# Zero rows of the experts' lists laid earlier and longer, eleven shared tiles first, second attention's first queries stored ahead of the key load

## The chip, the cores and the metric

One core of one Trainium2 chip runs the whole program in one launch. The metric is device time in microseconds (us), the median of the runs. The engines are TensorE (PE, with its weight loads PEld), VectorE (DVE), ScalarE (ACT), GpSimd (POOL) and SyncE (SP). SP computes nothing here; it issues nearly all DMAs of the main path.

## The reference, cut to what matters

`x` is 16 batches of 100 rows of 256 values; the context is 16 batches of 361 rows.

```python
x = x + tanh(g_xattn[0]) * attention0(layernorm(x), ctx, ctx, mask)      # 16 heads of 16
x = x + tanh(g_ffn[0]) * ffn0(layernorm(x))                              # below
x = x + tanh(g_xattn[1]) * attention1(layernorm(x), ctx)
x = x + tanh(g_ffn[1]) * ffn1(layernorm(x))                              # top-1 of 8 LoRA experts

# ffn0: T = 1600 rows, E = 8 experts, top 2
scores = sigmoid(x @ W_gate_router)
_, sel = top_k(scores + expert_bias, 2)
shared = silu(x @ Wg_s) * (x @ Wu_s) @ Wd_s
out = shared.at[tok].add(w[:, None] * expert[sel](x[tok]))
```

## The kernel before

Four stages follow each other: attention 0, feed-forward 0, attention 1, feed-forward 1. Each engine has its own instruction list, written out by hand; semaphores tie them together. There is no planner. What a function does on one engine stands in that engine's block, so that `items`, `attn` or `step` exists five times.

**Feed-forward 0** (`items`, one definition each for ACT, DVE and PE) works through `NI` = 48 tiles: 16 shared tiles, one per batch of 100 rows, and `NT` = 32 routed tiles of `TM` = 128 rows. `NSH` = 10 shared tiles come first, then the 32 routed ones, then the last six shared ones. The loops are software pipelined: in turn n, PE does the up projection of tile n+1 (`up`, L2300 for a shared tile, `split_mm`, L1873, for a routed one), turns the hidden rows of tile n (`turn_hidden`, L2315) and does the down projection of tile n-1 (`down`, L2329).

The routed tiles read rows in the order of the experts. That order is made in DRAM: `scr_x` has for each expert a region of 1728 rows of 1 KB. `scatter(j)` on POOL (L805) writes the normalized rows of the pair j of batches, by four indirect DMAs, to the places that `posi` names. The places come from counts: `route_part` on DVE, `count_pair` on PE, `place_pair` and `position_part` on DVE. Pairs 0 to 6 are routed during attention 0; pair 7, the last one, is routed while the first shared tiles run. Its `route_part`s stand in DVE's turns 2 and 3, its `count_pair` and `count_all` in PE's turn 4, `place_pair` in DVE's turn 5, `tile_table` in turn 6 and `tile_rows` in turn 7. An expert's list is then filled up with one tile of zero rows. For that `tile_table` (L1391 to L1404) clears `yt[0]`, copies the total count of each expert to `tot` and writes `pad_row`, the first row behind each list. `zero_fill` on SP (L602, L604) waits for it, loads eight row numbers one after the other and issues eight DMAs of 128 rows.

After the zero rows SP waits for the table, for all scatters (`s_scat`) and for all zero rows (`s_zero`), in this order, and then loads the first routed tiles with `rows_load` (L609, L611). PE waits for the first of them in `turn_rows` (L2289), at the end of the last shared tile of the first run. Ahead of `zero_fill`, SP waits for the end of attention 0 and issues two context loads for attention 1 (L369).

**Between feed-forward 0 and attention 1** POOL gathers the routed results (`gather`, L709) for two batches' worth of rows at a time, DVE adds them (`combine`, L1705), and the layer norm of the first pair follows. In the head of `attn(1)` SP issues, in this order: `k_store(0)` (three DMAs of the key parts to DRAM, L392), `k_load(0)` (six DMAs back in another layout, L406), `ctx_load(2)` (L369), `pair_store(0)` (six DMAs of the query parts, L425), `pair_stored(0)` (a wait for their landing), four `q_load`s (L412), `k_store(1)`, `k_load(1)`, `pair_store(1)`, `k_store(2)` and `max_load(0)` (L496). PE's first scores (L2007) need the loaded keys and queries; its first transposed scores (L2030) need the maxima that `max_load(0)` brings.

All transfers that SP issues go through one queue (q1 of the page). The DMA section of the page counts 16 engines behind it.

Of the kernel before, what the change touches and what calls it, by code (L numbers as in the profile page):

```python
# [37 lines left out]
NSH = 10  # L38
# [31 lines left out]
def build(nc, io, out):  # L70
    ctx = ExitStack()
    with ctx:
# [264 lines left out]
        NTAB = 14  # L337
# [24 lines left out]
        def _(sp):  # L362
# [158 lines left out]
            def attn(l):  # L521
# [45 lines left out]
                if l == 0:  # L567
# [8 lines left out]
                if l == 0:  # L576
                    q_store(l, 2)
# [20 lines left out]
            def zero_fill():  # L598

                sp.wait_ge(s0["tab"], START + 3)  # L600
                for e in range(E):
                    r = nc.values_load(pad_row[0:1, e:e + 1], engines=(mybir.EngineType.SP,), min_val=0, max_val=E * REGION - TM,  # L602
                                       skip_runtime_bounds_check_because=COUNTED_ROWS)
                    sp.dma_start(scr_x[bass.ds(r, TM)], yt[0][:, :]).then_inc(s_zero, 16)  # L604
# [35 lines left out]
        def _(pool):  # L640
# [71 lines left out]
            def attn(l):  # L712
# [30 lines left out]
                else:  # L743
# [10 lines left out]
                    k3(l, 0)  # L754
                    gather(4)
                    split_pair(0)
# [63 lines left out]
        def _(act):  # L820
# [177 lines left out]
            def attn(l):  # L998
# [18 lines left out]
                if l == 1:  # L1017
                    pair_first(0, 7)
                    act.wait_ge(s_vones, NKEPT + 2)
                    v_copy(l, 0, 0, 0)  # L1020
                    pair_second(0)
                    v_copy(l, 0, 0, 1)
# [111 lines left out]
            def items(a, b):  # L1134
# [3 lines left out]
                for n in range(a - 1, b + 1):  # L1138
# [17 lines left out]
                    if n == NI - 6:  # L1156
                        scale_q(1)
                    if n == NI - 4:
                        split_first(1)
                        ctx_high(1, 1, 1, IB)  # L1160
# [48 lines left out]
        def _(dve):  # L1209
# [132 lines left out]
            def place_pair(j):  # L1342

                b0, b1 = 2 * j, 2 * j + 2
                dve.wait_ge(s0["cnt"], START + j + 1)
# [42 lines left out]
            def tile_table():  # L1388

                t = s0["tab"]  # L1390
                nc.vector.memset(yt[0][:, :], 0.0)  # L1391
                dve.wait_ge(s0["cnt"], START + NPAIR + 1)
                nc.vector.tensor_copy(tot[:, :], ps[0:S, 6, 0:E]).then_inc(t, 1)
                dve.wait_ge(t, START + 2)
                nc.vector.tensor_tensor(pad_row[:, :], tot[0:1, :], regions[0:1, :], ALU.add).then_inc(t, 1)
                nc.vector.tensor_tensor(more[:, :, :], bc(tot[:, :].unsqueeze(2), [S, E, NSTEP]),
                                        bc(constant("step").unsqueeze(1), [S, E, NSTEP]), ALU.is_gt).then_inc(t, 1)
                dve.wait_ge(t, START + 4)
                nc.vector.reduce_sum(tiles[:, :], more[:, :, :], axis=AX.X).then_inc(t, 1)
                dve.wait_ge(t, START + 5)  # L1400
                nc.vector.tensor_tensor(mine[:, :, :], bc(tiles[:, :].unsqueeze(1), [S, E, E]),
                                        constant("upto").rearrange("s (e f) -> s e f", f=E), ALU.mult).then_inc(t, 1)
                dve.wait_ge(t, START + 6)
                nc.vector.reduce_sum(upto[:, :], mine[:, :, :], axis=AX.X).then_inc(t, 1)  # L1404

            def tile_rows():

                t = s0["tab"]
                dve.wait_ge(t, START + 7)
# [3 lines left out]
                dve.wait_ge(t, START + 8)  # L1413
                nc.vector.reduce_sum(ei[:, :], past[:, :, :], axis=AX.X).then_inc(t, 1)
                nc.vector.tensor_tensor(starts[:, :, :], past[:, :, :], done, ALU.mult).then_inc(t, 1)
                dve.wait_ge(t, START + 10)
                nc.vector.reduce_max(cx[:, :], starts[:, :, :], axis=AX.X).then_inc(t, 1)
                dve.wait_ge(t, START + 11)
                nc.vector.scalar_tensor_tensor(row[:, :], cx[:, :], -float(TM), constant("slot")[0:1, :], ALU.mult, ALU.add).then_inc(t, 1)
                dve.wait_ge(t, START + 12)  # L1420
                nc.vector.scalar_tensor_tensor(row[:, :], ei[:, :], float(REGION), row[:, :], ALU.mult, ALU.add).then_inc(t, 1)
                nc.vector.tensor_scalar(expert[:, :], ei[:, :], float(E - 1), None, ALU.min)
                dve.wait_ge(t, START + 13)
                nc.vector.scalar_tensor_tensor(x_row[:, :], ei[:, :], float(E), row[:, :], ALU.is_lt, ALU.mult).then_inc(t, 1)

            def result_rows():

                r, base = s0["rt"], routed(NPAIR)
                dve.wait_ge(s0["tab"], START + 7)
# [140 lines left out]
            def last_step0(b):  # L1570
# [47 lines left out]
            def attn(l):  # L1618
# [15 lines left out]
                else:  # L1634
# [3 lines left out]
                    ctx_low(1, 0, 0)  # L1638
                    combine(2)
                    pair_rest(0, 7)  # L1640
# [49 lines left out]
                else:  # L1690
                    for j in range(3, NFIRST):
# [86 lines left out]
            def items(a, b):  # L1778
                for n in range(a - 1, b + 1):
# [6 lines left out]
                    if n == NSH - 1 and b == NSH:  # L1786
                        low_piece(NPIECES - 1)
# [6 lines left out]
                    if n == 2:  # L1794
                        for k in range(6):
                            route_part(NPAIR - 1, k)
                    if n == 3:
                        for k in range(6, 11):
                            route_part(NPAIR - 1, k)
                        dve.wait_ge(s0["rt"], START + route_base(NPAIR - 1) + 9)  # L1800
# [694 lines left out]
```

## Time and profile before

| | us |
|---|---|
| median of 3 runs | 889.56 (889.07 to 893.3) |
| profiled execution, whole | 894.05 |
| its span, first to last instruction | 892.1 |
| mean granted clock of TensorE | 0.947 of full speed |

| engine | busy us | share | instructions |
|---|---|---|---|
| PE | 786.3 | 88% | 7990 |
| DVE | 585.9 | 66% | 1772 |
| ACT | 470.2 | 53% | 1004 |
| POOL | 225.0 | 25% | 213 |

The stages lie at 0 to about 346 us (attention 0), 346 to 473 us (feed-forward 0), 473 to about 765 us (attention 1) and from there to the end (feed-forward 1). A busy share is a mean over stages with different limits; how long a queue or an engine waits at a stage's border is read from the timeline and from the chain that ended last.

### The profile page before, as it was taken

What the parts mean: (1) busy time and instruction counts of PE and PEld (TensorE: products, weight loads), DVE (VectorE), ACT (ScalarE), POOL (GpSimd) and SP (SyncE); (2) the same over time, 40 slices, a digit from 0 to 9 for tenths busy, and PEclk for the clock granted to TensorE, in tenths of its full rate; (3) what the DMA queues carried; (4) which work ended last, traced back from release to release, by engine and by line L of the source; (5) the groups of instructions that cost most, each with busy time, mean ns of one, the idle gap of its engine ahead of it and who ended that gap; (6) DMA issues with size and microseconds to landing.
All of it is one profiled execution on the core that took longest, in us unless ns stands there. A gap on an engine that the chain in (4) does not pass through costs nothing.

```text
span 892.1 us, 22242 instructions
## 1 busy us (share of the span) xinstructions
PE 786.3 (88%) x7990; PEld 611.5 (69%) x7990; DVE 585.9 (66%) x1772; ACT 470.2 (53%) x1004; POOL 225.0 (25%) x213
## 2 busy tenths in 40 slices
PE   5568999999999887789997569999999998878996
PEld 3346777777777664479985347677777776567996
DVE  4867777787777655754536478788788777463332
ACT  2425566556655455336653146566666564635453
POOL 2536222243432327100016244224212111000000
PEclk9889999999999998989999769999999999879999
DMA  6966877786986922223327767886978884000001
GB/s 187 238 142 160 176 155 164 164 183 147 186 177 132 221 73 71 66 79 119 124 72 216 165 130 148 198 173 156 201 157 171 172 175 83 2 1 1 18 19 37
DMA packets 150649, 117.28 MB, mean 131 GB/s; under 512 B 80956, under 2 KB 142120, under 8 KB 150536
## 3 DMA queue, kind: packets, MB, share of 16 engines
q1 hardware_dynamic: 143472, 105.71, 53.6%
q0 software_dynamic: 4096, 6.57, 2.6%
q10 hardware_dynamic: 2976, 3.61, 1.4%
q8 instruction: 64, 1.05, 0.5%
q14 instruction: 41, 0.34, 0.1%
HBM read 77.84 MB, written 37.76 MB: 130 GB/s over the span
## 4 chain that ended last, share of the span: by engine, by line
PE 66%; DVE 10%; DMA 8%; issue 5%; SPq 5%; ACT 4%; POOL 2%; DVEq 0%; ACTq 0%; POOLq 0%
PE ps L1873 19%; PE ps L2007 8%; PE ps L1981 8%; PE ps L2030 6%; PE ps L2040 6%; PE ps L2026 3%; PE ps L2064 3%; DMA cT<-in_ctxT 2%; DVE mx L1506 2%; PE ps L2300 2%; ACT prob L941 2%; DMA scr_q<-qp 1%; PE ps L2329 1%; DMA QS<-scr_q 1%; PE ps L2050 1%
## 5 line engine op out<-in xcount | busy, mean ns | idle before, releaser
L941 ACT ACTIVATE prob<-ps 128x400 f32<-128x400 f32 (+1 forms) x384 | 182.6, 500 | 94.3 <-PE ps L2030 87.8
L2007 PE MATMUL ps<-KS,QS 96*100 96x361 bf16 x512 | 166.9, 341 | 26.4 <-DMA QS<-scr_q 10.8
L1502 DVE CUSTOM_DVE_ANT_0 ps<-ps,biasq 100x361 f32<-100x361 f32 x256 | 135.8, 542 | 55.3 <-PE ps L2007 51.8
L1506 DVE TENSOR_REDUCE mx<-ps 100x1 f32<-100x361 f32 x256 | 126.9, 527 | 49.7 <-PE ps L2007 48.7
L2030 PEld LDWEIGHTS ps<-QS,KS 98*128 98x128 bf16 x1536 | 110.0, 101 | 53.7 <-issue 9.3
L2030 PE MATMUL ps<-QS,KS 98*128 98x100 bf16 x1536 | 134.7, 211 | 9.8 <-DMA QS<-mp 5.2
L1981 PE MATMUL ps<-cT,wk 128*128 128x361 f32 x256 | 100.3, 502 | 12.9 <-DMA ident<-in_ident 9.5
L2007 PEld LDWEIGHTS ps<-KS,QS 96*100 96x100 bf16 x512 | 64.4, 127 | 62.9 <-DVE mx L1502 16.9
L682 POOL TENSOR_TENSOR kp<-kr,kp 128x722 bf16<-128x722 f32 x32 | 48.4, 1514 | 150.5 <-ACT kp L912 150.5
L2040 PE MATMUL ps<-prob,V 128*17 128x100 f32 (+1 forms) x3072 | 82.5, 257 | 0.2 <-ACT xT L851 0.2
L2040 PEld LDWEIGHTS ps<-prob,V 128*17 128x17 f32 (+1 forms) x3072 | 67.0, 100 | 13.7 <-issue 10.5
L907 ACT ACTIVATE kp<-ps,bk 128x361 bf16<-128x361 f32 x64 | 35.3, 553 | 63.2 <-PE ps L1981 52.1
L1981 PEld LDWEIGHTS ps<-cT,wk 128*128 128x128 f32 x256 | 48.0, 204 | 29.9 <-DMA ident<-in_ident 9.5
L2026 PE MATMUL ps<-biasT,ident_bf 128*128 128x400 bf16 (+1 forms) x192 | 64.9, 338 | 1.3 <-ACT prob L941 1.0
L1873 PE MATMUL ps<-wvh,cTh 128*128 128x256 f32 x192 | 60.4, 314 | 2.2 <-DVE cTl L1479 1.5
L709 POOL DMA_INDIRECT yg<-scr_y,yposi x32 | 33.9, 1059 | 100.2 <-DMA scr_y<-yt 92.0
L1873 PE MATMUL ps<-wvl,cTh 128*128 128x256 f32 x192 | 54.3, 283 | 0.0
L1873 PE MATMUL ps<-wvh,cTl 128*128 128x256 f32 x192 | 54.2, 282 | 0.0
L1740 DVE TENSOR_TENSOR hlo<-hh,hhi 128x400 fp32r<-128x400 f32 x32 | 18.3, 576 | 53.9 <-ACT hhi L1188 53.7
L1487 DVE SCALAR_TENSOR_TENSOR kr<-ps,bk,kp 128x361 f32<-128x361 f32 x64 | 37.5, 590 | 16.5 <-ACT kp L907 16.5
L1750 DVE TENSOR_TENSOR hx<-ps,sg 128x192 f32<-128x192 f32 (+1 forms) x48 | 17.1, 357 | 45.9 <-ACT sg L1106 43.0
L805 POOL DMA_INDIRECT scr_x<-xn,posi x32 | 36.1, 1128 | 27.7 <-DVE posi L1361 19.3
(226 smaller groups left out, 1631.7 us busy)
## 6 DMA issues: line engine op xcount, KB each, us to landing
scr_k<-kp SPq DMA_DIRECT2D x96, 180.5 KB, 5.0
KS<-scr_k SPq DMA_DIRECT2D x64, 270.8 KB, 3.8
cT<-in_ctxT SPq DMA_DIRECT2D x32, 361.0 KB, 5.0
KS<-scr_k SPq DMA_DIRECT2D x64, 180.5 KB, 4.1
QS<-scr_q SPq DMA_DIRECT2D x64, 150.0 KB, 4.2
KS<-scr_k SPq DMA_DIRECT2D x64, 90.2 KB, 4.2
scr_q<-qp SPq DMA_DIRECT2D x24, 200.0 KB, 2.7
scr_q<-qp SPq DMA_DIRECT2D x48, 100.0 KB, 5.2
```

Source lines behind the costliest of these rows:

```text
L682: nc.gpsimd.tensor_tensor(kp[:, 2, :, :], kr[:, :, :], kp[:, 1, :, :], ALU.subtract).then_inc(a["k3"], 1)
L805: nc.gpsimd.indirect_dma_start(scr_x, bass.IndirectOffsetOnAxis(posi[:, c, b:b + 1], 0), normalized(b), None).then_inc(s_scat, 16)
L941: nc.scalar.activation(prob[0:KROWS[t], t, hg, :], ps[0:KROWS[t], c % 2, 0:HQ * S], ACT.Exp).then_inc(a["exp"], 1)
L1487: nc.vector.scalar_tensor_tensor(kr[:, m, :], ps[:, 4 + m, 0:S2], bk[l][:, m:m + 1], kp[:, 0, m, :], ALU.add, ALU.subtract).then_inc(a["k_ ...
L1502: nc.vector.tensor_tensor_reduce(ps[0:S, banks[h % len(banks)], 0:S2], ps[0:S, banks[h % len(banks)], 0:S2], biasq[p][:, :], 1.0, -3.0e38, ...
L1506: nc.vector.reduce_max(mx[:, h:h + 1], ps[0:S, banks[h % len(banks)], 0:S2], axis=AX.X).then_inc(a["max"], 1)
L1873: x = mm(dst, w_parts[wp], x_parts[xp], start=first and j == 0, stop=last and j == 2)
L1981: x = mm(ps[:, 4 + m, 0:S2], w_attn[l]["k"][:, k, m * P:(m + 1) * P], cT[p][:, k, 0:S2], start=k == 0, stop=k == KT - 1)
L2007: mm(ps[0:S, banks[h % len(banks)], 0:S2], QS[p][0:SROWS, h, :], KS[p][0:SROWS, h * S2:(h + 1) * S2], start=True, stop=True).then_inc(a["s ...
L2026: mm(dst, ident_bf[0:rows, :], bc(biasT[p][0:rows, t, :].unsqueeze(1), [rows, HQ, S]), start=True, stop=False)
L2030: x = mm(ps[:, c % 2, j * S:(j + 1) * S], KS[p][:, h * S2 + t * P:h * S2 + (t + 1) * P], QS[p][:, h, :], start=l == 1, stop=l == 1 or j == ...
L2040: x = mm(ps[32 * j:32 * j + HD + 1, 6, hg * S:(hg + 1) * S], V1[p][0:KROWS[t], t, HQ * hg + j, :], prob[0:KROWS[t], t, hg, j * S:(j + 1) * ...
```

## The change

- `zero_fill` no longer waits for the last pair's counts. `pad_row` is now made from the totals without pair 7, at the end of attention 0. The totals without the last pair come from a new `sum_up(NPAIR - 2)` on DVE and a new call of `count_all` on PE. As pair 7 may add up to 200 rows to a list, 200 + 128 = 328 zero rows are laid per expert instead of 128. The source is `yt[0]`, partitions 0 to 81, each read four times (82 * 4 = 328).
- The rows of pair 7 must come on top of the zero rows: `scatter(NPAIR - 1)` on POOL now waits for all eight zero transfers.
- The routing of pair 7, the table and the later `low_piece`s stand one turn earlier; `low_piece(11)` joins 9 and 10, one in each of the turns 7 to 9.
- `NSH` is 11: eleven shared tiles run first and five last. `scale_q`, `split_first`, `ctx_high`, `wv_low` and `combine(1)` in the last turns stand earlier.
- In the head of `attn(1)` SP issues `pair_store(0)` ahead of `k_load(0)`, the first two `q_load`s ahead of `ctx_load(2)`, and `max_load(0)` ahead of `k_store(2)`. PE projects the first queries ahead of all values; DVE's `pair_rest(0)` comes ahead of `combine(2)`; POOL's `split_pair(0)` ahead of `gather(4)`; ACT's `pair_second(0)` ahead of both value copies.

```diff
-NSH = 10
+NSH = 11
...
+        ZROWS = 2 * S + TM
+        ZPART = 82
...
                 k_store(l, 0, 0, l * IB)
                 if l == 0:
                     q_store(l, 0, (0, 1))
+                else:
+                    pair_store(0)
                 for half in range(2):
                     k_load(l, 0, 0, l * IB, half, True)
...
                 if l == 1:
+                    pair_stored(0)
+                    for half in range(2):
+                        q_load(l, 0, 0, half)
                     ctx_load(l, 2, 0, False)
-                    pair_store(0)
-                    pair_stored(0)
-                    for p in range(2):
-                        for half in range(2):
-                            q_load(l, p, p, half)
+                    for half in range(2):
+                        q_load(l, 1, 1, half)
...
+                if l == 1:
+                    max_load(l, 0, 0)
                 k_store(l, 2, 0, 1 + l * IB)
-                max_load(l, 0, 0)
...
                 for e in range(E):
-                    sp.dma_start(scr_x[bass.ds(r, TM)], yt[0][:, :]).then_inc(s_zero, 16)
+                    sp.dma_start(scr_x[bass.ds(r, ZROWS)].rearrange("(p j) d -> p j d", p=ZPART),
+                                 bc(yt[0][0:ZPART, :].unsqueeze(1), [ZPART, ZROWS // ZPART, D])).then_inc(s_zero, 16)
...
             def scatter(j):
...
+                if j == NPAIR - 1:
+                    pool.wait_ge(s_zero, 16 * (1 + E))
...
-                low_piece(1)
+                route(NPAIR - 2)
+                sum_up(NPAIR - 2)
                 add_attention(0, b - 1)
                 stats(F0, b - 1, sa[0]["x"], b)
-                route(NPAIR - 2)
+                low_piece(1)
                 low_piece(2)
                 place_pair(NPAIR - 2)
                 positions(NPAIR - 2)
+                dve.wait_ge(s0["cnt"], START + NPAIR)
+                nc.vector.tensor_tensor(pad_row[:, :], ps[0:1, COUNT_BANK[NPAIR - 2], 0:E], regions[0:1, :], ALU.add).then_inc(s0["tab"], 1)
+
+            def sum_up(j):
+
+                dve.wait_ge(s0["rt"], START + route_base(j) + 9)
+                nc.vector.tensor_tensor(everyone[:, :], before[:, 1, :], wsel[:, 2 * j + 1, :], ALU.add).then_inc(s0["tab"], 1)
...
-                    if n == 2:
+                    if n == 1:
                         for k in range(6):
                             route_part(NPAIR - 1, k)
-                    if n == 3:
+                    if n == 2:
                         for k in range(6, 11):
                             route_part(NPAIR - 1, k)
...
+                        sum_up(NPAIR - 1)
+                    if n == 3:
+                        low_piece(8)
                     if n == 4:
-                        low_piece(8)
-                    if n == 5:
                         place_pair(NPAIR - 1)
                         positions(NPAIR - 1)
+                    if n == 5:
+                        tile_table()
                     if n == 6:
-                        tile_table()
-                    if n == 7:
                         tile_rows()
-                    if n == 8:
-                        low_piece(9)
-                        low_piece(10)
+                    if 7 <= n < 10:
+                        low_piece(n + 2)
...
                     if n == NI - 2:
                         combine(0)
-                    if n == NI - 1:
                         combine(1)
...
-                    if n == 4:
+                    if n == 3:
                         pe.wait_ge(s0["sc"], START + NPAIR)
                         count_pair(NPAIR - 1)
-                        count_all()
+                        count_all(6, 4)
```

## Rows read from the trace of the kernel before

**Rows 1.** The page: the span and its instructions.

```profile
span 892.1 us, 22242 instructions
```

**Rows 2.** Windows: stretch, length, busy us of PE, PEld, DVE, ACT, POOL; clock, DMA share, GB/s.

```profile
380.70:388.00 7.30, 7.19 (x22) 5.65 (x23) 1.93 (x5) 1.16 (x4) 0.00 (x0) 0.53 0.22 65
...
472.90:501.30 28.40, 15.26 (x58) 11.30 (x58) 13.20 (x27) 7.71 (x14) 13.85 (x14) 0.80 0.84 220
501.30:519.96 18.66, 11.88 (x45) 7.36 (x46) 12.67 (x31) 4.15 (x7) 4.09 (x5) 0.77 0.96 186
```

**Rows 3.** Timeline of PE: start, us, instruction, idle time before it.

```profile
368.14 1.46 PE L2300 MATMUL ps<-Wgu,xT 128*100 128x384 f32 x4
...
370.48 1.46 PE L2300 MATMUL ps<-Wgu,xT 128*100 128x384 f32 x4
...
373.66 0.38 PE L2315 MATMUL ps<-ident,hx 100*96 100x100 f32 x2 [0.69 <-DVE hx L1750]
380.70 1.45 PE L2289 MATMUL ps<-ident,xg 128*128 128x128 f32 x4 [6.66 <-DMA xg<-scr_x]
...
490.38 3.03 PE L1927 MATMUL ps<-xT,wq 128*128 128x200 f32 x8 [0.59 <-ACT xT L851]
```

**Rows 4.** Timeline of SP: its context loads, then the eight zero transfers.

```profile
347.04 1.26 SPq L369 DMA_DIRECT2D cT<-in_ctxT  x2
...
370.05 6.64 SPq L604 DMA_DIRECT2D scr_x<-yt  x8
```

**Rows 5.** The chain that ended last: three transfers, start of issue and us.

```profile
376.35 1.68 DMA scr_x<-yt
...
514.19 5.72 DMA QS<-mp
...
617.31 1.95 DMA QS<-mp
```

**Rows 6.** Timeline of POOL: first and last of the last pair's four scatters; their landing.

```profile
367.67 1.07 POOL L805 DMA_INDIRECT scr_x<-xn,posi  x1 [11.41 <-DVE posi L1361]
...
371.64 0.99 POOL L805 DMA_INDIRECT scr_x<-xn,posi  x1 [0.30 <-issue]
...
DMA to landing us min/median/max: 2.7/2.8/3.0
```

**Rows 7.** Timeline of DVE: the last operation of the table.

```profile
373.16 0.18 DVE L1424 SCALAR_TENSOR_TENSOR x_row<-ei,row 1x32 int32<-1x32 f32 x1
```

**Rows 8.** Narrow windows over transfers; last two columns: DMA share, GB/s.

```profile
747.25:747.50 0.25, 0.25 (x5) 0.25 (x4) 0.00 (x0) 0.00 (x0) 0.25 (x1) 1.00 1.56 416
760.10:760.20 0.10, 0.10 (x8) 0.00 (x0) 0.00 (x0) 0.00 (x0) 0.00 (x0) 1.00 0.16 32
376.40:376.80 0.40, 0.00 (x0) 0.00 (x0) 0.40 (x1) 0.00 (x0) 0.00 (x0) 1.00 0.89 312
890.00:890.80 0.80, 0.00 (x0) 0.00 (x0) 0.00 (x0) 0.00 (x0) 0.00 (x0) 0.50 0.66 218
```

**Rows 9.** Waits of PE, 470 to 535 us: in total, times, longest.

```profile
PE ps L2007 <- DMA QS<-scr_q: 7.9, 1, 7.9
PE ps L2030 <- DMA QS<-mp: 5.2, 1, 5.2
```

**Rows 10.** Timeline of SP in the head of attention 1.

```profile
477.32 4.43 SPq L392 DMA_DIRECT2D scr_k<-kp  x3
485.79 2.64 SPq L406 DMA_DIRECT2D KS<-scr_k  x6
...
489.20 3.57 SPq L425 DMA_DIRECT2D scr_q<-qp  x6
498.50 2.08 SPq L412 DMA_DIRECT2D QS<-scr_q  x4
```

**Rows 11.** Timeline of POOL: last issue of the second gather; landing of gathers, 460 to 530.

```profile
468.63 1.01 POOL L709 DMA_INDIRECT yg<-scr_y,yposi  x1 [0.30 <-issue]
...
DMA to landing us min/median/max: 2.8/3.1/7.5
```

More of the change, by code:

```diff
@@ L601, in zero_fill @@
                 for e in range(E):
-                    r = nc.values_load(pad_row[0:1, e:e + 1], engines=(mybir.EngineType.SP,), min_val=0, max_val=E * REGION - TM,
+                    r = nc.values_load(pad_row[0:1, e:e + 1], engines=(mybir.EngineType.SP,), min_val=0, max_val=E * REGION - ZROWS,
                                        skip_runtime_bounds_check_because=COUNTED_ROWS)
-                    sp.dma_start(scr_x[bass.ds(r, TM)], yt[0][:, :]).then_inc(s_zero, 16)
+                    sp.dma_start(scr_x[bass.ds(r, ZROWS)].rearrange("(p j) d -> p j d", p=ZPART),
+                                 bc(yt[0][0:ZPART, :].unsqueeze(1), [ZPART, ZROWS // ZPART, D])).then_inc(s_zero, 16)
             def rows_load(i):
@@ L754, in attn @@
                     k3(l, 0)
+                    split_pair(0)
                     gather(4)
-                    split_pair(0)
                     norm_pair(Q1, 1)
@@ L1019, in attn @@
                     act.wait_ge(s_vones, NKEPT + 2)
-                    v_copy(l, 0, 0, 0)
                     pair_second(0)
-                    v_copy(l, 0, 0, 1)
+                    for part in range(2):
+                        v_copy(l, 0, 0, part)
                 for m in range(KT):
@@ L1155, in items @@
                         high_piece(NFIRST + n)
-                    if n == NI - 6:
+                    if n == NI - 9:
                         scale_q(1)
-                    if n == NI - 4:
+                    if n == NI - 7:
                         split_first(1)
@@ L1638, in attn @@
                     ctx_low(1, 0, 0)
+                    pair_rest(0, 7)
                     combine(2)
-                    pair_rest(0, 7)
                     combine(3)
@@ L1690, in attn @@
                 else:
+                    nc.vector.memset(yt[0][:, :], 0.0).then_inc(s0["tab"], 1)
                     for j in range(3, NFIRST):
@@ L1816, in items @@
                         shares()
-                    if n == NI - 3:
+                    if n == NI - 5:
                         wv_low(1)
@@ L1918, in count_pair, with count_all @@
                 mm(dst, ones[:, 0:S], before[:, :, :], start=False, stop=True).then_inc(s0["cnt"], 1)
+            def count_all(bank, ready):
+                pe.wait_ge(s0["tab"], START + ready)
+                mm(ps[:, bank, 0:E], ones[:, :], everyone[:, :], start=True, stop=True).then_inc(s0["cnt"], 1)
             def project_pair(j, bank):
@@ L2130, in step @@
                         pe.wait_ge(sq[j % 2]["rest1"], START + KT * JQ + j // 2 + 1)
+                if l == 0 and not has_b:
+                    count_pair(NPAIR - 3)
                 weigh(l, b, u, 0)
@@ L2137, in step @@
                     next_score(10 + t)
-                if l == 0 and not has_b:
-                    count_pair(NPAIR - 3)
                 if not has_b and l == 1:
@@ L2194, in attn @@
                     norm_pair(Q1, 0)
-                    values(0, 0, range(1))
                     pe.wait_ge(s_wq[l], 1)
                     project_pair(0, 7)
-                    values(0, 0, range(1, NKT))
+                    values(0, 0, range(NKT))
                     keys(1, 1, l * IB)
@@ L2244, in attn @@
                     count_pair(NPAIR - 2)
+                    count_all(COUNT_BANK[NPAIR - 2], 1)
                 turn_o(l, B - 1, B - 1)
@@ L2269, in _ @@
             attn(0)
-            def count_all():
-                pe.wait_ge(s0["tab"], START + 1)
-                mm(ps[:, 6, 0:E], ones[:, :], everyone[:, :], start=True, stop=True).then_inc(s0["cnt"], 1)
             def expert_of(n):
@@ L2365, in _ @@
             pe.wait_ge(s0["rt"], START + route_base(NPAIR - 2) + 10)
+            pe.wait_ge(s0["tab"], START + 2)
             items(0, NSH)
```

34 lines of the change are left out of this document (15 added, 19 removed).

## The prediction

> **What bounds the kernel now.** I read the page first: TensorE is busy for 88% of the span of 892.1 us [rows 1] and holds the largest part of the chain that ended last. So a change pays only where TensorE stands still or runs at its lower clock. The windows by stage come next [rows 2]. From 380.7 to 388.0 us, after a wait, TensorE works nearly all the time, at a granted clock of 0.53, about the lower of its two levels (1.2 of 2.4 GHz); from 472.9 to 520.0 it works for 27.1 of 47.1 us. The change goes at these stretches and at the wait ahead of the first.
>
> The timeline of PE shows the last shared tile's hidden rows turned at 373.66, then 6.66 us of nothing until the first routed rows arrive at 380.70 [rows 3]. SP explains the wait: it issues eight zero transfers from 370.05 on for 6.64 us [rows 4], and the last of them lands 1.68 us after 376.35, at 378.03 [rows 5]. From there to the first routed matmul is 380.70 - 378.03 = 2.67 us. The table was done at 373.34 [rows 7], and the last scatter, issued at 371.64, landed about 2.8 us later, at 374.4 [rows 6]. So the zero rows end last, by 3.6 us. In the head of attention 1 there are two waits, 7.9 us for the first queries and 5.2 us for the maxima [rows 9].
>
> **Part 1: the zero rows.** They leave the path that they were on, but pair 7's scatters now wait for them. All hangs on when 8 * 328 rows of 1 KB, 2.69 MB, have landed; before it was 8 * 128, 1.05 MB.
>
> *Start.* At the end of attention 0 DVE gets two small operations more in front of its last sums (`sum_up`, `pad_row`), like the one of 0.18 us in [rows 7]: 0.35 us. SP issues its two context loads from 347.04 for 1.26 us [rows 4], so from 347.4 to 348.7. Then come the zero transfers, 6.64 / 8 = 0.83 us apart, behind 739 KB of context in the same queue. At the 312 GB/s of a window over one 128-row transfer [rows 8] these take 2.4 us. I let the zero data begin at 351.9.
>
> *Rate.* This is the term that decides. Four windows [rows 8] show transfers. One of 128 rows: share 0.89 of the 16 engines, 312 GB/s. The output store, 100 rows of four times 1 KB, undisturbed: share 0.66, 218 GB/s, and never near the other's. The maxima, whose target has two rows: share 0.16, 32 GB/s. (Packets overlap a little on an engine, so that a share can lie somewhat over the engines in use; the window at 747.25 even shows 1.56.) If the rows of a transfer were dealt out as evenly as can be, 100 rows would make 15 portions of at most seven, and a share like that of 128 rows. It is 0.66, near 10/16, and 10 is the largest number up to 16 that divides 100. 16 divides 128, and 2 divides 2. One reading fits all three: a transfer runs on as many engines as the largest number up to 16 that divides its rows. The new transfers have 82 rows (of four times 1 KB), and 82 = 2 * 41. That gives **two engines**.
>
> Per engine the output store moves 218 / 10 = 21.8 GB/s, the 128-row one 312 / 16 = 19.5. I take 21.8, since it has the same shape as the new transfer: 43.6 GB/s, and 2.69 MB / 43.6 = 61.6 us. The fastest window of the four has 416 GB/s, 26 per engine: 51.7 us. At 17 GB/s per engine, an estimate of the output store's mean with its slow first half (218 GB/s in its second half, some 130 before it), it would be 79 us.
>
> The Trainium skill, page "DMA: Bandwidth & Descriptors", section "Why a DMA increments its semaphore by 16 and not by 1", has the same rule: the engines are the largest k up to 16 that divides the slowest dimension on both sides, 10 for 100 partitions. The trace agrees, with its share of 0.66; 82 is in no run here. The same page's "Where 436 GB/s comes from" gives 16 ports 435 GB/s, 27.2 each; an estimate by it is 2.69 MB / 54.4 = 49.4 us. The trace's 21.8 per engine is lower, and by the page my forecast would be 12 us less.
>
> *End.* 351.9 + 61.6 = 413.5. The rest is a chain of known steps. The last pair's four scatters are 371.64 - 367.67 = 3.97 us from first to last issue, and the last lands 2.8 us later [rows 6]; then SP and the first row load as before, 2.67 us. 413.5 + 3.97 + 2.8 + 2.67 = 422.9 against 380.70: **+42.2 us**. Queued behind the waiting scatter on POOL is only attention 1's work, which is far from due; on SP the row loads, and behind these all tiles. TensorE waits from about 376 to 423. Its clock at the restart stays as in [rows 2], 0.53 for some 7 us, so nothing comes back there.
>
> **Part 2: routing one turn earlier, eleven shared tiles first.** A shared tile's turn is 370.48 - 368.14 = 2.34 us [rows 3]. Routing pair 7 and the table end some 2.3 us earlier; with the zero rows last, that is worth nothing. It would cost nothing either: DVE has idle time between its turns. The eleventh tile fills 2.34 us of a wait and is taken off the five last ones. Whether that comes back depends on the gathers. The second one's last issue is at 468.63 and lands 2.8 to 3.1 us later, at about 471.6 [rows 11]. `combine(1)` now stands ahead of the sum on which TensorE's first key projection waits, and it waits for that landing, by then due 2.34 us too early. I take **-0.5 us** of the 2.34, with 0 and 2.34 as the ends.
>
> **Part 3: the head of attention 1.** SP now issues the six query stores behind the third key store, from 477.32 + 4.43 = 481.8, while it used to wait for the key store to land. The key load's issues follow from 485.79 to 488.43 as before [rows 10], and the stores have landed by then or shortly after. The first query load is issued at about 488.7 instead of 498.50 [rows 10]. It lies behind the key load's data, and I give it until 494.5. TensorE's own work before the first score, the second pair's projection, ended at 490.38 + 3.03 = 493.4 before [rows 3], so this is its floor. First scores at 494.5 instead of 501.30: -6.8 of the 7.9 us. The maxima's load goes ahead of the third key store and so has less in front of it. It took 5.72 us; a later one of the same kind, with less in the queue, takes 1.95 [rows 5]. The six stores of pair 1 and the second key load still lie ahead of it, so I take somewhat less than half of the difference, -1.7. Together **-8.5 us**. The ends: -2, if the same bytes in another order only move the wait (the queue moves 220 and 186 GB/s in these two stretches, [rows 2]), and -13.1, the two waits whole. `combine(2)` behind `pair_rest(0)` and `gather(4)` behind `split_pair(0)` fill time in which DVE and POOL wait. Later steps of attention 1 are held by TensorE, so what is gained here stays.
>
> **The sum.** +42.2 - 0.5 - 8.5 = +33.2 us. The profiled execution took 894.05 us (span 892.1 and 1.95 around it) and would take 927.3. The median of the runs, 889.56, is 4.5 below it: **923 us**.
>
> **Rivals.**
>
> *A: the zero transfers spread over ten engines or more.* For it: the destination is one contiguous piece, which could be cut in another way than by its source's 82 rows. Against it: the output store's 0.66, with 100 rows on the SBUF side. Then 2.69 MB at 218 GB/s or more last 12.3 us, to 364.2, and pair 7's scatters can start at 367.67 - 2.34 = 365.3 as if nothing were there. They have landed by 372.1, the first row load by 374.7. TensorE turns the eleventh tile's hidden rows at about 375.7 (373.66 + 2.34, less 0.3 for the table's smaller delay) and goes on at once: 380.70 - 375.7 = -5.0. With no long stand the clock stays up, and 7.3 us at 0.53 become 3.9: -3.4. With -0.5 and -8.5: -17.4, **872 us**. The point from which it turns: a landing 17.4 - 3.4 = 14 us later, at about 379, takes all gain away; that is 2.69 MB in 27 us, 99 GB/s, five engines.
>
> *B: two engines, and the head of attention 1 gives nothing.* For it: the same bytes pass the same queue, and it is full (share 0.96 in the stretch before the first transposed scores, [rows 2]). Against it: shares of the queue are far lower while PE waits for the queries, since the queue then waits for a landing. +42.2 - 0.5 - 2 = +39.7: **929 us**.
>
> *C: two engines, at the fastest window's 26 GB/s each.* Two engines alone have the memory to themselves. Against it: the output store had it to itself too. 61.6 - 51.7 = 9.9 less: **913 us**.
>
> **How the numbers follow.** Two engines as forecast 0.56, B 0.14, C 0.16, A 0.12, and 0.02 for the rest (a few engines, near no change). The range is the two-engine cases: from 905 (C, with all of part 3's upper end) to 940 (79 us for the zero rows less a part of it), which leaves out A and the tails. Faster by over 0.5% (what a measurement here can just tell from no change, 4.4 us): 0.12. Within: 0.01. Slower: 0.87.
>
> **What would show it.** Right: SP issues the zero transfers at about 349 to 356; DMA shares of some 0.13 to 0.2 at 40 to 50 GB/s from 352 to past 400; POOL's last four scatters near 414; PE idle by some 45 us ahead of L2289; the wait for QS<-scr_q in the head of attention 1 down to 1 or 2 us. Wrong: zero data over before 366 at over 200 GB/s and PE's wait at L2289 near nothing (A); a rate per engine well off 21.8 GB/s moves the time by 2.8 us for each GB/s; scores that start no earlier than 24 us after the last shared tile (B).

## The result and the profile after

The changed kernel takes 918.96 us (median of 10 runs, 913.71 to 924.76), the kernel before 890.29 us beside it (10 runs, 889.04 to 897.22). The ratio is 1.031, 95% interval 1.0277 to 1.0343: slower, by 28.7 us. The forecast was 923 us, 905 to 940. The profiled execution took 920.67 us.

The page of the kernel after: span, and four lines of the 40 slices (digits are tenths; each slice is 23 us).

```profile
span 918.4 us, 22247 instructions
...
PE   5479999999999889008999569999999999878996
...
PEclk9789999999999999657999979999999999779998
DMA  6966877778788532112332987888986885000001
GB/s 202 226 173 143 165 165 167 148 181 179 156 172 181 110 99 78 48 46 86 112 121 70 243 173 177 166 178 169 188 182 140 182 172 106 2 1 1 19 18 36
```

Two slices of PE are 0; over them the granted clock falls to 0.6 and 0.5 of full speed, 0.5 being the lower of its two levels, and the DMA line shows one tenth at 48 and 46 GB/s. The timeline of SP says what is under way there:

```profile
342.78 1.26 SPq L371 DMA_DIRECT2D cT<-in_ctxT  x2
345.04 46.45 SPq L610 DMA_DIRECT2D scr_x<-yt  x8
412.09 10.77 SPq L618 DMA_DIRECT2D xg<-scr_x  x7
```

A window over that time (stretch, length, busy us of PE, PEld, DVE, ACT, POOL; clock, share, GB/s), the chain that ended last, and PE's first routed rows:

```profile
352.00:400.00 48.00, 17.26 (x79) 10.87 (x77) 15.47 (x45) 8.03 (x20) 0.00 (x0) 0.71 0.14 48
```

```profile
385.70 18.13 DMA scr_x<-yt
403.85 0.04 POOLq L811
404.72 1.07 POOL scr_x L814
...
408.69 2.68 DMA scr_x<-xn,posi
...
412.95 2.09 DMA xg<-scr_x
```

```profile
414.24 0.66 PE L2301 MATMUL ps<-ident,xg 128*128 128x128 f32 x2 [44.98 <-DMA xg<-scr_x]
```

A share of 0.14 is about 2 of 16 engines, at 48 / 2 = 24 GB/s each. The zero rows land at 385.70 + 18.13 = 403.83, POOL's four scatters and the row load follow one behind the other, and TensorE has stood for 45 us; before, its wait was 6.66 us [rows 3].

Where the time went, by milestones read from the PE timelines of both kernels (us from the span's start):

| | first routed rows | last shared down ends | first key projection | first transposed score | span |
|---|---|---|---|---|---|
| before | 380.70 | 472.89 | 473.37 | 519.96 | 892.1 |
| after | 414.24 | 505.14 | 508.24 | 548.70 | 918.4 |
| difference of the stretch | +33.5 | -1.3 | +2.6 | -6.1 | -2.4 |

The sum is +26.3 us (spans; the whole executions differ by 26.6).

PE's waits from 330 to 600 us in the kernel after (in total, times, longest):

```profile
PE ps L2301 <- DMA xg<-scr_x: 45.2, 2, 45.0
PE ps L2024 <- DMA QS<-scr_q: 5.1, 1, 5.1
PE ps L1998 <- issue: 3.1, 1, 3.1
PE ps L1998 <- DMA cT<-in_ctxT: 3.0, 2, 2.0
...
PE ps L2047 <- DMA QS<-mp: 1.4, 1, 1.4
```

Against [rows 9] the queries' wait fell from 7.9 to 5.1 and the maxima's from 5.2 to 1.4, but a wait of 3.1 ahead of the first key projection and waits for a context piece are new.

### The profile page after: what moved, and what is told of

Read it like the earlier page. It is cut to its first block, busy times and chain, and to the rows that moved or that the text cites. A ratio compares the mean times of both kernels' runs of the same rounds, so it can differ in the third digit from the quotient of the medians.

```text
span 918.4 us, 22247 instructions
## 1 busy us (share of the span) xinstructions
PE 782.9 (85%) x7992; PEld 608.9 (66%) x7992; DVE 582.2 (63%) x1773; ACT 469.4 (51%) x1004; POOL 223.1 (24%) x213
## 4 chain that ended last, share of the span: by engine, by line
PE 61%; DVE 10%; DMA 10%; SPq 8%; issue 5%; ACT 4%; POOL 1%; DVEq 0%; ACTq 0%; POOLq 0%
PE ps L1885 19%; PE ps L1998 8%; PE ps L2024 7%; PE ps L2047 5%; PE ps L2057 5%; SPq L610 4%; PE ps L2043 3%; PE ps L2081 2%; DMA cT<-in_ctxT 2%; DMA QS<-scr_q 2%; DVE mx L1513 2%; DMA scr_x<-yt 2%; ACT prob L950 2%; DMA scr_q<-qp 2%; DVE ps L1509 1%
## 5 line engine op out<-in xcount | busy, mean ns | idle before, releaser
L716 POOL DMA_INDIRECT yg<-scr_y,yposi x32 | 33.2, 1038 | 97.8 <-DMA scr_y<-yt 89.6
L2301 PE MATMUL ps<-ident,xg 128*128 128x128 f32 x64 | 13.0, 286 | 45.2 <-DMA xg<-scr_x 45.2
```

## Experiments

They ran in three groups, each beside runs of the kernel before, whose medians there were 902.1, 898.5 and 894.1 us. So times are compared by their ratio to before. "112 * 3" is the changed kernel with its zero rows laid in another shape.

### The shape of the zero transfers

**112 * 3 rows.** Same change, same place, the rows rounded up to 336 (the regions 8 rows longer), so that 112 partitions of the source carry three rows each.

```diff
-REGION = B * S + TM
+REGION = B * S + TM + 8
...
-        ZROWS = 2 * S + TM
-        ZPART = 82
+        ZROWS = 2 * S + TM + 8
+        ZPART = 112
```

> The changed kernel with 336 zero rows per expert, laid as 112 rows of three times 1 KB, and 8 rows more in each expert's region; all else as in the changed kernel. Theory (a transfer runs on as many engines as the largest number up to 16 that divides its rows): 16 engines, 2.75 MB at some 310 GB/s, zero rows landed before 366 us, TensorE's wait at the first routed rows 0 to 2 us instead of 45, its clock up there, 870 to 876 us. Rival (the 2.6 times larger amount, the step-0 source or the wait put ahead of the last scatters costs the time, whatever the shape): 905 to 920 us. Rival (the pipeline's wait is hidden again, but the head of attention 1 gives nothing): 878 to 884 us.

Measured: 875.8 us (4 runs), ratio 0.974, interval 0.9688 to 0.9798. A window over its zero transfers, and PE at the first routed rows:

```profile
346.00:355.00 9.00, 8.96 (x51) 6.14 (x50) 4.92 (x23) 8.05 (x16) 3.59 (x2) 1.00 0.88 275
```

```profile
369.14 0.39 PE L2301 MATMUL ps<-ident,xg 128*128 128x128 f32 x2
369.91 0.44 PE L2301 MATMUL ps<-ident,xg 128*128 128x128 f32 x2 [0.38 <-DMA xg<-scr_x]
```

275 GB/s in place of 48, the wait is gone, the rows are there 45.1 us earlier than in the kernel after, and the span is 45.5 us shorter (872.9). With the shape of these transfers alone altered, the change is faster than the kernel before: its whole loss hangs on this shape.

**8 * 41, 4 * 82 and 41 * 8 rows.** The 328 rows of the change, only `ZPART` altered.

```diff
-        ZPART = 82
+        ZPART = 8        # and, in the two others, 4 and 41
```

> The changed kernel with the same 328 zero rows per expert laid as 8 rows of 41 times 1 KB, so the same bytes and destination. Theory (divisor): 8 engines at 24 GB/s each, 192 GB/s, 14 us, landed at 362 to 367 us, about as without a wait: 872 to 880 us. Rival (the source's partitions matter, and fewer of them are slower): slower than the changed kernel, over 920 us. Rival (bytes or the wait itself): 915 to 922 us.

> The same 328 zero rows laid as 4 rows of 82 times 1 KB. Theory (divisor): 4 engines, 96 GB/s, 28 us, landed at 375 to 380 us, TensorE's wait 15 to 20 us: 888 to 896 us. Rival (source partitions): over 920 us. Rival (bytes or the wait itself): 915 to 922 us.

> The same 328 zero rows laid as 41 rows of eight times 1 KB. Theory (divisor, 41 is prime): 1 engine, 24 GB/s, 112 us, landed at about 460 us, TensorE's wait about 100 us: 970 to 980 us. Rival (bytes or the wait itself): 915 to 922 us. Rival (rows dealt out as evenly as can be, 41 in 16 portions of at most 3): 14 engines, about 873 us.

Measured (one run each): 928.75, 971.18 and 984.07 us beside 902.1. Windows over the zero transfers, of 8 * 41, of 4 * 82, of 41 * 8:

```profile
360.00:390.00 30.00, 11.26 (x51) 6.94 (x49) 11.05 (x32) 4.04 (x12) 0.00 (x0) 0.74 0.42 52
```

```profile
360.00:440.00 80.00, 10.23 (x46) 6.32 (x44) 10.33 (x26) 3.76 (x12) 0.00 (x0) 0.59 0.21 26
```

```profile
360.00:440.00 80.00, 8.66 (x40) 5.36 (x38) 9.22 (x23) 2.54 (x9) 0.00 (x0) 0.57 0.07 24
```

The last is as expected in its rate, one engine at 24 GB/s; its time is 4 us over the 970 to 980 expected. The first two were expected near the kernel before or under it, and were not; they fall where the recorded rival had them, over 920 us, whose reason was that fewer source partitions are slower. The shares fit eight and four engines (0.42 and 0.21 of 16, a little under 8/16 and 4/16), but on average each moves only 52 / 8 = 26 / 4 = 6.5 GB/s. The number of engines is not all. What sets these shapes apart is that one engine reads a single source row (one partition of `yt[0]`), 41 or 82 times, where in 82 * 4 and 41 * 8 it reads 41 partitions. Or it might be where the engines write. Two more kernels were built on this.

**8 * 41, rows dealt in turn.** The same source, other neighbours in the target.

```diff
-sp.dma_start(scr_x[bass.ds(r, ZROWS)].rearrange("(p j) d -> p j d", p=ZPART),
+sp.dma_start(scr_x[bass.ds(r, ZROWS)].rearrange("(j p) d -> p j d", p=ZPART),
```

> The changed kernel with its zero rows in 8 parts of 41 (as in the run with 8 * 41, where an engine moved only 6.5 GB/s), but dealt row by row: row j of the region comes from source row j modulo 8, so that the rows that one engine writes lie 8 KB apart and no longer follow one another. Theory S (an engine is slow since it reads the same row of the source 41 times, all from one partition): nothing changes, a DMA share of 0.4 to 0.45 at 50 to 54 GB/s, TensorE waits about 41 us, 926 to 931 us on a base of 902. Theory D (slow is the writing of neighbouring rows by one engine while others write elsewhere): 190 GB/s or so, zero rows landed in 14 us, 872 to 880.

**16 * 21 rows** (336 rows, regions as for 112 * 3, `ZPART = 16`).

> The changed kernel with 336 zero rows laid as 16 * 21, so 16 engines, each with one source row that it reads 21 times. Theory S (an engine that reads a single source row again and again gives 6.5 GB/s): 16 * 6.5 = 104 GB/s, 2.75 MB in 26.5 us, landed near 373; TensorE waits some 8 to 12 us at the first routed rows, the time is 8 to 14 us above that of 112 * 3 rows, about 1 % under the kernel before. Theory of the divisor alone (16 engines, whatever they read): as 112 * 3, 250 to 310 GB/s, landed at about 354, no wait, 872 to 880 on a base of 902.

Measured: 913.67 and 892.4 us (one run each) beside 894.1. Windows, of 8 * 41 dealt in turn and of 16 * 21:

```profile
360.00:390.00 30.00, 8.88 (x41) 5.42 (x39) 9.42 (x23) 2.54 (x9) 0.00 (x0) 0.70 0.42 52
```

```profile
350.00:368.00 18.00, 17.09 (x79) 10.72 (x77) 14.73 (x45) 7.86 (x19) 0.00 (x0) 1.00 0.83 103
```

The rates are as theory S forecast (52; 16 * 6.5 = 104): the target's order changes nothing in them, and sixteen engines that read one partition each give 103 GB/s, not the 275 of 112 * 3. The times are not quite: the first was to be 24 to 29 us over its base and is 20, the second is that of the kernel before and not 1 % less, for TensorE waited 14.3 us, not 8 to 12.

Theory S also says why: an engine that reads one row again and again is slow. That part does not hold. It shows where the transfers run out and the engines end one after another. Windows in the middle and near the end, of 4 * 82 and of 16 * 21:

```profile
440.00:450.00 10.00, 0.00 (x0) 0.00 (x0) 0.00 (x0) 0.00 (x0) 0.00 (x0) 0.50 0.21 26
451.25:451.75 0.50, 0.00 (x0) 0.00 (x0) 0.00 (x0) 0.00 (x0) 0.00 (x0) 0.50 0.11 25
```

```profile
360.00:369.00 9.00, 7.09 (x32) 4.25 (x30) 8.06 (x18) 1.99 (x7) 0.00 (x0) 1.00 0.83 102
370.00:370.50 0.50, 0.00 (x0) 0.00 (x0) 0.00 (x0) 0.00 (x0) 0.00 (x0) 1.00 0.56 102
```

The share falls by a third to a half and the rate stays. With 0.11 of 16, under two engines, each still busy moves some 14 GB/s, though it reads the same single row as before. So the 6.5 is no engine's own rate: the engines share a limit, and it grows with the source, 26, 52 and 103 GB/s for partitions 0 to 3, 0 to 7 and 0 to 15. That is 26 for each four neighbouring partitions, about what one engine alone moves in 41 * 8 (24). One reading fits all these runs: engines that read neighbouring partitions share one way out of them. It was not tested: no run lets the engines read single rows that lie far apart. What is shown is that two things set the rate, how many engines the rows can be dealt to and over how few partitions the source lies.

**The kernel before, with 82 * 2 rows.** One thing of the change alone, at the old place.

```diff
-REGION = B * S + TM
+REGION = B * S + TM + 36
...
-sp.dma_start(scr_x[bass.ds(r, TM)], yt[0][:, :]).then_inc(s_zero, 16)
+sp.dma_start(scr_x[bass.ds(r, 164)].rearrange("(p j) d -> p j d", p=82),
+             bc(yt[0][0:82, :].unsqueeze(1), [82, 2, D])).then_inc(s_zero, 16)
```

> The kernel before, with one thing of the change alone: its eight zero transfers, at their old place and awaited as before, have 164 rows as 82 * 2 rows in place of 128 rows of one each. Theory (the 82 rows of the source side confine a transfer to two engines, and all of the change's loss is that): 8 * 164 KB = 1.34 MB at 48 GB/s last 28.0 us in place of the 8 us of before. TensorE's wait for the first routed rows rises from 6.7 to 26 to 28 us, and the time to about 910 us on a base of 890 (ratio 1.020 to 1.026), though nothing else of the change is in it. Rival (the loss of the change comes from the new wait of POOL's scatters, the moved routing or the larger number of bytes): the wait stays within 3 us of 6.7 and the ratio within 1.000 to 1.005.

Measured: 917.55 us (4 runs), ratio 1.029, interval 1.0227 to 1.0353. Its window and its first routed rows:

```profile
374.00:398.00 24.00, 0.00 (x0) 0.00 (x0) 1.26 (x2) 0.00 (x0) 0.00 (x0) 0.50 0.14 48
```

```profile
402.16 1.48 PE L2290 MATMUL ps<-ident,xg 128*128 128x128 f32 x4 [30.26 <-DMA xg<-scr_x]
```

The wait grew by 30.26 - 6.66 = 23.6 us and the time by 23.5 (917.55 - 894.09), where about 20 was expected and a wait of 26 to 28. No moved routing, no new wait of the scatters, half the bytes, and still nearly the whole loss: the rival falls.

### The other parts, with 112 * 3 rows

Each of the next four takes one other part of the change back, or moves one step.

**Without the part in the head of attention 1** (stores, loads and their neighbours as before, on all engines; the cut shows SP).

```diff
                 if l == 0:
                     q_store(l, 0, (0, 1))
-                else:
-                    pair_store(0)
...
                 if l == 1:
+                    ctx_load(l, 2, 0, False)
+                    pair_store(0)
                     pair_stored(0)
-                    for half in range(2):
-                        q_load(l, 0, 0, half)
-                    ctx_load(l, 2, 0, False)
-                    for half in range(2):
-                        q_load(l, 1, 1, half)
+                    for p in range(2):
+                        for half in range(2):
+                            q_load(l, p, p, half)
...
-                if l == 1:
-                    max_load(l, 0, 0)
                 k_store(l, 2, 0, 1 + l * IB)
-                if l == 0:
-                    max_load(l, 0, 0)
+                max_load(l, 0, 0)
+                if l == 0:
...
```

> The kernel with the zero rows as 112 rows of three, with the head of attention 1 put back on every engine as before the change (query stores behind the key load and the context load, maxima behind the third key store). Theory (my part 3, worth 8.5 us): 8.5 us slower than with the new head, both waits of TensorE back to 7 to 8 and 5 us. Second theory, from the changed kernel's trace (new waits eat half): 3.5 us come back by the first transposed scores and some 2 more behind them, where the lower clock went away: 5 to 6 us slower than with the new head. Rival (the queue carries the same bytes, nothing is gained): within 2 us of it.

**With `count_pair(NPAIR - 3)` behind the third group of transposed scores, as before.** The change moved it on PE, in the last step of attention 0, ahead of `weigh`.

```diff
-                if l == 0 and not has_b:
-                    count_pair(NPAIR - 3)
                 weigh(l, b, u, 0)
...
                     next_score(10 + t)
+                if l == 0 and not has_b:
+                    count_pair(NPAIR - 3)
```

> The kernel with the zero rows as 112 rows of three, and PE's count of the third pair from the end put back behind the third group of transposed scores in the last step of attention 0. Theory (this move, which my prediction did not cost, lets the last two pairs be routed earlier and ends attention 0 earlier): first shared tile some 2.5 us later, the whole 2 to 3.5 us slower than with the move. Rival (the order of DVE's last sums did it, not the count): within 1 us of it.

**With ten shared tiles first** (`NSH = 10`, its weight pieces laid as before).

> The kernel with the zero rows as 112 rows of three, with ten shared tiles first and six last. Theory (the eleventh tile only fills a wait that would else be there, and its place at the end is bounded by the gathers): TensorE waits about 2.5 us more at the first routed rows, and 2.3 us less for the first key projection of attention 1; within 1 us of the version with eleven. Rival (the eleventh tile is worth its whole 2.34 us): 2 to 3 us slower.

**With `combine(1)` one turn later**, behind the second gather's landing.

```diff
                     if n == NI - 2:
                         combine(0)
+                    if n == NI - 1:
                         combine(1)
```

> The kernel with the zero rows as 112 rows of three, with combine(1) back in the last but one turn's place of before (behind the sum of tile 15). Theory (combine(1) waits for the second gather, and the first key projection waits behind it): TensorE's wait ahead of the first key projection goes from 3.2 to about 0.5 us; the second projection still waits behind combine(1), so 1 to 1.5 us faster in all. Rival (the chain runs by the norm, not by the keys): the same within 0.5 us.

Measured (3 rounds each):

| kernel | us | ratio, 95% interval | first shared tile | rows to last down | last down to first transposed score | span |
|---|---|---|---|---|---|---|
| 112 * 3 | 875.8 | 0.9743 (0.9688 to 0.9798) | 341.02 | 86.84 | 43.61 | 872.9 |
| without the head | 882.66 | 0.9849 (0.9801 to 0.9897) | 339.96 | 86.95 | 49.01 | 879.9 |
| count behind | 876.51 | 0.9772 (0.9725 to 0.9818) | 344.73 | 87.07 | 43.96 | 874.9 |
| ten tiles first | 880.38 | 0.9815 (0.9769 to 0.9862) | 341.67 | 90.64 | 41.70 | 877.6 |
| `combine(1)` later | 876.89 | 0.9780 (0.9731 to 0.9828) | 340.89 | 88.44 | 42.17 | 873.3 |

The last four columns are us from one trace each. The intervals of the first two just don't overlap, the others do, so the stretches of the traces say more. Without its head the stretch to the first transposed score is 5.4 us longer, with these waits of PE:

```profile
PE ps L2020 <- DMA QS<-scr_q: 7.5, 2, 7.3
PE ps L2043 <- DMA QS<-mp: 5.0, 1, 5.0
```

These are the two waits of [rows 9] come back; up to the first transposed score the head of the change is worth 5.4 us. The span is 7.0 us longer; so the rival, within 2 us, falls, while the 8.5 and the 5 to 6 us that were expected are not told apart. The eleventh tile takes 90.64 - 86.84 = 3.8 us out of the routed stretch and 1.9 come back in the next. Of the 3.8 some 1.5 is the clock, by an estimate: behind the first 15 us it was 0.98 in the trace with ten tiles and 1.00 in the other, 0.02 of 75 us. `combine(1)` a turn later takes the 3.2 us ahead of the key projection away, to 0.5, yet a wait for DVE is there in its place (the longest 4.4 us, 2.0 before):

```profile
PE ps L1910 <- DVE xn L1263: 5.6, 3, 4.4
```

It gives back what it won; the span is that of 112 * 3, as the rival said, and not 1 to 1.5 us less.

`count_pair` is a step that the prediction did not price at all. It sets when DVE can place pair 5. DVE's timeline, of the kernel before, of the kernel after, and of the one with the count behind:

```profile
335.86 0.17 DVE L1346 TENSOR_TENSOR place<-ps,regions 100x16 f32<-100x16 f32 x1 [5.46 <-PE ps L1918]
```

```profile
330.99 0.17 DVE L1355 TENSOR_TENSOR place<-ps,regions 100x16 f32<-100x16 f32 x1 [2.43 <-PE ps L1930]
```

```profile
334.05 0.17 DVE L1355 TENSOR_TENSOR place<-ps,regions 100x16 f32<-100x16 f32 x1 [5.42 <-PE ps L1930]
```

DVE's wait halves, what is queued behind it on DVE (routing, then the last sums of attention 0) ends earlier, and the first shared tile starts 3.7 us sooner. Single traces scatter by as much, but over all of them the move still shows: that tile starts at 339.3 to 343.4 us in the eleven kernels with it, at 343.9 to 346.3 in the three without (82 * 2 rows at the old place is the third). The spans differ by 2.0 only, and the ratios' intervals overlap, so how much of the 3.7 reaches the end is open.

**The context piece ahead of the first queries**, with 112 * 3 rows: a try at the two waits that are left.

```diff
                     pair_stored(0)
+                    ctx_load(l, 2, 0, False)
                     for half in range(2):
                         q_load(l, 0, 0, half)
-                    ctx_load(l, 2, 0, False)
```

> The changed kernel with 336 zero rows as 112 * 3 and, in the head of attention 1, the load of the third context piece issued ahead of the first two query loads in place of behind them. With 112 * 3 rows TensorE waits there 3.6 us for that piece and 5 us for the queries. If each wait is set by its own transfer's turn in the queue: the wait for the context goes to below 1 us, that for the first queries rises by 1 to 2 us, 1 to 2 us faster than 112 * 3 alone, ratio to before 0.971 to 0.975. Rival (the two waits trade one for one): ratio 0.974 to 0.977, the first transposed score no earlier after the last shared tile than with 112 * 3, 43.6 us.

Measured: 871.34 us beside 894.09, ratio 0.9765, interval 0.9706 to 0.9824. PE at the first scores, in 112 * 3 and in this one:

```profile
481.45 1.45 PE L2024 MATMUL ps<-KS,QS 96*100 96x361 bf16 x4 [5.13 <-DMA QS<-scr_q]
484.78 2.77 PE L1998 MATMUL ps<-cT,wk 128*128 128x361 f32 x4 [1.88 <-DMA cT<-in_ctxT]
...
499.59 0.35 PE L2047 MATMUL ps<-QS,KS 98*128 98x100 bf16 x4 [1.42 <-DMA QS<-mp]
```

```profile
485.44 1.45 PE L2024 MATMUL ps<-KS,QS 96*100 96x361 bf16 x4 [9.04 <-DMA QS<-scr_q]
486.68 2.61 PE L1998 MATMUL ps<-cT,wk 128*128 128x361 f32 x4
...
499.66 0.35 PE L2047 MATMUL ps<-QS,KS 98*128 98x100 bf16 x4 [1.47 <-DMA QS<-mp]
```

The context's wait is gone, the queries' is 3.9 us longer, the first transposed score comes as late as it did (43.5 us behind the last down projection, 43.6 before): one for one, as the rival said. The ratio lies between the two forecasts and decides nothing. The version to keep is the change with 112 * 3 rows, in either order of these loads.

## Why the prediction was right

**What bounds, and the deciding term: right.** The prediction read from three shares in [rows 8] that a transfer runs on as many engines as the largest number up to 16 that divides its rows, and made two engines of 82. Shares of 0.14 with 82 rows, 0.07 with 41, 0.42 with 8, 0.21 with 4, and 0.83 and 0.88 with 16 and 112 bear it out, and 82 * 2 rows in the kernel before show that two engines alone cost 23.5 us at the old place. The Trainium skill, page "DMA: Bandwidth & Descriptors", section "Why a DMA increments its semaphore by 16 and not by 1", has that rule, and the trace agrees with it in these six shapes. The same page of the Trainium skill, section "Where 436 GB/s comes from", gives 435.2 GB/s for 16 ports, 27.2 for one; by an estimate from it two would move 54.4 GB/s. The window shows 48, and the measurement decides.

**The zero rows' term, +42.2: measured +33.5.** Three parts of it were mis-sized.
- *Rate*: 21.8 GB/s per engine were taken from the output store, 24 were measured. 2.69 MB / 48 = 56.0 us in place of 61.6: 5.6 less.
- *Start*: 351.9 was taken; 403.83 - 56.0 = 347.8, worked back from the landing, came out, 4.1 less. The prediction let attention 0 end 0.35 us later, for two small operations on DVE. It ended earlier: the context loads stand at 342.78, at 347.04 before [rows 4]. Missed was PE's `count_pair(NPAIR - 3)` ahead of `weigh`; 3.7 us come back when it is put behind.
- *The chain behind the landing*: 9.4 us forecast, 414.24 - 403.83 = 10.4 measured. The scatters take 3.97 and 2.68 us as in [rows 6]; 0.9 more lies between the landing (403.83) and the first scatter (404.72), a step that the forecast did not have.

**The tail, -0.5: measured +1.3** (-1.3 in the routed stretch, +2.6 ahead of the key projection). The step was right that `combine(1)` would stand waiting for the gather in front of the sum on which the key projection depends. DVE's timeline in the kernel after shows it:

```profile
506.28 1.01 DVE L1721 SCALAR_TENSOR_TENSOR x_sb<-yg,wj,x_sb 100x256 f32<-100x256 f32 x2 [1.10 <-DMA yg<-scr_y,yposi]
```

But the price was put too low: to that wait come two sums and the statistics behind it on DVE, and more than the 2.34 us of the tile is given back ahead of the key projection.

**The head of attention 1, -8.5: measured -6.1** (-5.4 with 112 * 3 rows, taken apart). The queries were to wait for 1 to 2 us and waited for 5.1. The step that failed is the sentence that gives the first query load until 494.5: the first scores were to start 21.6 us behind the last down projection (472.9) and started 25.3 behind it, after 28.4 before. By its own sign for rival B, scores no earlier than 24 us, the prediction would have called the head worthless; the maxima made up for it. Windows from the first key projection to the first transposed score, of the kernel before and of the one after:

```profile
473.37:519.96 46.59, 27.13 (x103) 18.62 (x104) 25.40 (x57) 11.86 (x21) 17.94 (x19) 0.79 0.89 207
```

```profile
508.24:548.70 40.46, 27.23 (x103) 18.10 (x104) 22.13 (x54) 11.70 (x21) 14.93 (x17) 0.79 0.95 210
```

At a share of 0.95 the queue has little room, and a transfer that goes first delays another. So the third context piece, behind the first queries, became a new wait. The swap of the two loads, which won nothing, shows the same. The maxima's -1.7 was too little: their wait fell by 3.8.

**What is left, -2.4.** From the first transposed score to the end the two kernels have the same work. 112 * 3 and its twin with the context piece first have it too, and need 373.3 and 369.7 us; 8 * 41 rows, with the same work there again, dealt in turn or not, 369.3 and 379.4. A difference of this size is within what one execution differs from another, and I give it no cause.

**The rivals.** A (ten engines or more, 872 us) is what the kernel with 112 * 3 rows became: its mechanism is real. Its gain of 17.4 us compares with 19.2 between the two traced spans. The first routed rows came 11.6 us earlier where 5.0 were forecast, 5.3 of it since attention 0 ended earlier; clock, tail and head gave 3.6 less than forecast, and what is behind them took 1.2 more. (The median of 875.8 lies 26.3 under its own base of 902.1, with an interval of 18 to 28.) Its clock term holds: windows over the first routed rows, of 112 * 3 and of ten tiles first, have 1.00 where [rows 2] has 0.53.

```profile
369.14:376.44 7.30, 6.92 (x45) 6.20 (x44) 5.18 (x12) 3.06 (x10) 0.00 (x0) 1.00 0.31 90
```

```profile
369.36:376.66 7.30, 6.88 (x42) 6.17 (x43) 4.74 (x11) 2.79 (x9) 0.00 (x0) 1.00 0.29 87
```

The routed stretch of 112 * 3 is 92.19 - 86.84 = 5.35 us shorter, 2.34 of it the eleventh tile and 3.0 left for the clock, 3.4 forecast. A's turning point, about 99 GB/s, fits as well, by one run: at 103 GB/s (16 * 21) the time was 892.4 beside 894.1, no change.

B (the head gives nothing) is refuted by 5.4 and 6.1 us. C (26 GB/s per engine) is not refuted: 24 were measured, between its 26 and the forecast's 21.8. Its zero term, 42.2 - 9.9 = 32.3, is even nearer to the measured 33.5 than the forecast's 42.2, and its 913 us is 6 from the median where 923 is 4.

The sum was 33.2 us and the traced spans differ by 26.3. A zero term 8.7 us too large stood against a tail 1.8 and a head 2.4 too good, and 2.4 came from nowhere that the forecast had. Between the medians 4 us are left, since the profiled run lay 1.7 us above its median and not 4.5. The mechanism was right, and part of the closeness was luck.

## What to carry to other kernels

Before a transfer's shape is changed, count two things: the largest number up to 16 that divides its slowest dimension (82 gives 2, 112 gives 16), and over how many partitions the source lies (16 partitions gave 103 GB/s, 112 gave 275, both on 16 engines); a few rows of padding, 328 to 336, were worth 45 us here. Read the share column of a narrow window as engines out of 16 first, then divide the GB/s by them: two numbers that a lone rate hides. Look at the end of the transfers too: a rate that stays while the share falls belongs to something that the engines share, and the quotient is then no engine's own speed. And when a diff moves several steps, look at each engine's queue for what stands behind a moved one: the 3.7 us that the prediction missed lay in one line on another engine.

## What the hardware showed beyond that

- Rows of 1 KB read again and again from SBUF partitions 0 to 3, 0 to 7 and 0 to 15 come out at 26, 52 and 103 GB/s, with 4, 8 and 16 engines on them, and in the first still at 25 when under two were left. One or two engines with 41 partitions each move 24 GB/s apiece. Sixteen on 112 partitions move 275.
- SP stands while such transfers wait. Its eight issues took 6.64 us before [rows 4], 10.01 with 112 * 3 rows, but 46.45 in the kernel after, where the prediction had them over by about 356, and 94.75 with 41 * 8:

```profile
344.44 94.75 SPq L610 DMA_DIRECT2D scr_x<-yt  x8
```

Here nothing was due on SP in that time. Where it issues loads for other work, a transfer on few engines would hold these up too.
